# Other slots for totals, residuals and the gate transpose in two expert stages

### Which function is being tuned?

```python
t = t + _L0_ffn_ref(_ln_t(t), ...)      # first expert stage
#   probs = softmax(x @ gate_w + gate_b); top 2 of 16, renormalised -> dispatch
#   hidden = silu(x @ w1) * (x @ w2);  expert_out = hidden @ w3
#   out = sum over experts of expert_out * dispatch
...
t = t + _L1_ffn_ref(_ln_t(t), ...)      # second expert stage
#   top 2 of 8; xe = layernorm(x) * ln_g + ln_b
#   h = gelu(xe @ W1 + b1);  y = h @ W2 + b2;  out = weighted sum of the two
```

### What does the change do?

The numbers of some slots. In the SiLU stage the transpose of x, the copies out of it, the router, the steps of the choice, the tanh and the gates come one slot later, and the transpose of the gates and its copy two slots later. In the GELU stage the transpose of the first half's total comes one slot earlier and its residual two, and both come one slot earlier for the second half.

```diff
     if gelu:
         at_sum, at_centre, at_square, at_variance, at_norm = 1, 3, 4, 5, 7
         at_turn, at_high, at_router, at_top, at_tanh, at_gates = 14, (15, 16), 19, (20, 20, 20, 20), 23, 24
-        at_half, at_residual, at_channels, at_last, at_last_residual, at_columns = 23, 25, 27, 7, 8, 29
+        at_half, at_residual, at_channels, at_last, at_last_residual, at_columns = 22, 23, 27, 6, 7, 29
     else:
         at_sum, at_centre, at_square, at_variance, at_norm = 0, 1, 3, 5, 6
-        at_turn, at_high, at_router, at_top, at_tanh, at_gates = 10, (11, 13), 15, (16, 17, 18, 19), 21, 22
-        at_half, at_residual, at_last, at_last_residual, at_columns = 23, 24, 6, 7, 26
+        at_turn, at_high, at_router, at_top, at_tanh, at_gates = 11, (12, 14), 16, (17, 18, 19, 20), 22, 23
+        at_half, at_residual, at_last, at_last_residual, at_columns = 23, 24, 6, 7, 28
```

### What did one profiled run look like?

One profiled execution on the slowest core, in us unless ns is written; L12 is line 12 of the kernel. 1 busy time (PEld: TensorE's weight loads), 2 busy tenths in 40 slices (PEclk: granted clock), 3 DMA queues, 4 the chain that ended last, 5 costly groups with the idle time before them and its releaser, 6 DMA issues. The chain is left out here.

```text
span 4055.3 us, 85812 instructions
## 1 busy us (share of the span) xinstructions
PE 3646.2 (90%) x27552; PEld 1431.0 (35%) x27552; DVE 2559.0 (63%) x4657; ACT 1845.1 (45%) x3213; POOL 1687.5 (42%) x1762
## 2 busy tenths in 40 slices
PE   6999969888889888888899589999699999999998
PEld 3555523222223223222233244444333333333333
DVE  5888857777777777777778456666444444444443
ACT  3555534333333333333344222333266666666665
POOL 4555424343333344333344323333245455454443
PEclk9999989999999999999999899999899999999999
DMA  1111134344433344433344367777333333333332
GB/s 62 54 54 54 45 104 98 87 100 100 98 92 77 83 99 100 100 78 81 92 100 98 82 111 119 118 115 116 80 85 86 86 86 86 86 86 86 84 82 58
DMA packets 244174, 355.79 MB, mean 88 GB/s; under 512 B 131248, under 2 KB 138288, under 8 KB 243376
## 3 DMA queue, kind: packets, MB, share of 16 engines
q1 hardware_dynamic: 239408, 345.65, 38.8%
q10 hardware_dynamic: 4608, 8.39, 0.8%
HBM read 308.09 MB, written 45.83 MB: 87 GB/s over the span
## 5 line engine op out<-in xcount | busy, mean ns | idle before, releaser
L331 POOL TENSOR_TENSOR F_total<-F_total,F_weighted 128x512 f32<-128x512 f32 x640 | 812.3, 1269 | 1523.4 <-DVE F_weighted L547 1025.5
L676 PE MATMUL F_h_bank<-F_xs,F_w_hi 128*128 128x512 f16 x3072 | 1184.5, 386 | 48.9 <-DVE F_hidden L526 45.4
L677 PE MATMUL F_h_bank<-F_xs,F_w_lo 128*128 128x512 f16 x3072 | 1177.2, 383 | 0.0
L687 PE MATMUL F_o_bank<-F_hidden,F_w_out 128*64 128x512 f32 x4096 | 1060.8, 618 | 91.2 <-DVE F_hidden L526 90.4
L392 ACT ACTIVATE F_silu<-F_h_bank 128x512 f32<-128x512 f32 x1024 | 611.9, 598 | 948.3 <-PE F_h_bank L677 931.6
L526 DVE TENSOR_TENSOR F_hidden<-F_silu,F_h_bank 128x512 f32<-128x512 f32 x1024 | 694.0, 684 | 425.9 <-ACT F_silu L392 302.3
L388 ACT ACTIVATE F_hidden<-F_h_bank,F_b 128x512 f32<-128x512 f32 x1024 | 645.0, 684 | 318.7 <-PE F_h_bank L677 315.0
L676 PEld LDWEIGHTS F_h_bank<-F_xs,F_w_hi 128*128 128x128 f16 x3072 | 301.0, 98 | 821.5 <-ACT F_silu L392 297.7
L1523 DVE TENSOR_TENSOR C_products<-C_y_bank,C_t 128x512 f32<-128x512 f32 x512 | 318.0, 684 | 222.3 <-PE C_y_bank L1585 222.3
L687 PEld LDWEIGHTS F_o_bank<-F_hidden,F_w_out 128*64 128x64 f32 x4096 | 227.7, 136 | 574.7 <-issue 485.1
L677 PEld LDWEIGHTS F_h_bank<-F_xs,F_w_lo 128*128 128x128 f16 x3072 | 303.0, 99 | 251.0 <-issue 10.5
(11 more groups left out here) (173 smaller groups left out, 3816.1 us busy)
## 6 DMA issues: line engine op xcount, KB each, us to landing
F_gate_bc<-gate_rows SPq DMA_DIRECT2D x768, 256.0 KB, 6.7
C_windows<-padded SPq DMA_DIRECT2D x256, 152.0 KB, 5.7
A_x_cm<-in_x SPq DMA_DIRECT2D x64, 128.0 KB, 2.7
A_x_half<-in_x SPq DMA_DIRECT2D x64, 128.0 KB, 2.7
rows<-A_out SPq DMA_DIRECT2D x32, 256.0 KB, 2.0
F_x_ln<-rows SPq DMA_DIRECT2D x32, 256.0 KB, 11.5
F_x<-rows SPq DMA_DIRECT2D x32, 256.0 KB, 4.0
rows<-F_y SPq DMA_DIRECT2D x32, 256.0 KB, 4.2
```

The lines of the kernel that those rows point to most:

```text
L331: nc.gpsimd.tensor_tensor(total[:, c, :], total[:, c, :], weighted[:, k % 2, :], ALU.add).then_inc(added, 1)
L676: nc.tensor.matmul(dst, w_hi[m][:, w:w + 128], cols, start=True, stop=False)
L677: nc.tensor.matmul(dst, w_lo[m][:, w:w + 128], cols, start=False, stop=True).then_inc(h2_ready if m else h1_ready, 1)
L687: last = nc.tensor.matmul(o_bank[64 * e:64 * e + 64, g % 2, :], w_out[:, column(u), :], hidden[:, u % ring, :], start=n < 2, stop=n >= upp ...
```

### What were the times without the change?

| what | value |
|---|---|
| time, median of 3 runs | 4055.98 us (4048.92 to 4057.53) |
| profiled execution, its own time | 4057.09 us |
| span of the profile | 4055.3 us |
| TensorE matmuls busy | 3646.2 us, 90% |
| VectorE / ScalarE / GpSimd busy | 63% / 45% / 42% |
| mean granted TensorE clock | 0.973 of 2.4 GHz |
| 1000 to 1500 us (first expert stage) | TensorE busy 446.53 us, VectorE 371.16 us |
| 3200 to 3600 us (second expert stage) | TensorE busy 375.10 us, ScalarE 260.34 us |

### What was expected?

It took TensorE's queue to bound both expert stages. 0.05 and 0.26 us made 0.3 us a sample, some 10 us over 32 samples, plus a few us from loop turns: 4042 us from 4055.98, range 4012 to 4070.

### What happened to the run time?

Change in run time: -2.2%.

The changed kernel takes 3964.24 us (median of 4 runs, 3960.81 to 3966.77); the kernel before, 4053.44 us (4 runs, 4048.92 to 4057.53). The ratio is 0.978, 95% interval 0.9763 to 0.9797: 2.2% faster, some 89 us. The forecast was 4042 us with a range of 4012 to 4070, so the gain is over six times the 14 us forecast (4055.98 - 4042).

A forecast was written before the change was run, and what follows sets the result against it.

The forecast's parts named there:

- The loop turns: First expert stage: gate rows spread about 3 us later might shorten the turns (3.8 us each), worth a few us.
- The strongest way to slower: Loop turns: later spread collides harder, 2 us more in each of 16 turns, about 4078 us; slower given 0.20.
- The 0.92 us before the gate transpose: First expert stage: this TensorE wait per sample goes, but mostly returns as waits for hidden products; hardly 0.05 us won.
- The 0.26 us before the input transpose: First expert stage: the input transpose one slot later frees TensorE's wait of 0.26 us a sample, counted as won.
- The steps beside GpSimd's addition: First stage, VectorE: two-operand steps starting beside it take 1.40 us, not 0.28; one each in find_first and find_second, gates half.
- The second expert stage: No gain: its 1.07 us wait a sample, before the second half's y transpose, stays, as VectorE's residual ends no earlier.

### Why was the prediction wrong, and where it was right?

The main cause of the gain is the loop turn, the branch back to the start of the loop's body, once in two samples. Moving the gate transpose of the first expert stage from slot 25 to 27 starts the broadcast of the gate rows (4 MB for a sample) 2.9 us later against VectorE's arrival at that branch, so less of it is queued there: VectorE's pause at each of the 12 turns fell from 7.04 to 3.75 us, and what a turn costs from 7.6 us (59.22 us between two gate transposes with a turn, 51.63 without) to 1.9 us (52.88 and 50.97). That is 68 us in all; another 20 us are 0.66 us in each of 31 intervals, from the wait before the gate transpose. With that transpose moved alone the kernel took 3967.9 us against 4053.1; with everything but it, 4052.9. With only the start of the broadcast moved later, by 2.4 and by 5.2 us, it took 4008.5 and 3972.3 us; with the start left and the bytes halved, 3979.3 us.

- **The loop turns: the step that failed.** The prediction saw that the later broadcast "might shorten the loop turns", since fewer transfers are queued, and took "a few us" for it. It brought 68. The direction was right and the size off by an order of magnitude. It priced a turn at TensorE's wait of 3.8 us alone. The turn cost 7.6 us: on the mean 4.9 us of waits, and 2.7 us more with the clock, which behind the pause was at 1.2 GHz for 6.8 us. And it never worked out how the pause would move with the lead of the broadcast, though the trace of the kernel before had both: 5.8 us of lead and 7.09 us of idle time. The runs with full transfers show 0.92 us less idle time, on the mean, for each us less of lead.
- **The strongest way to slower** was that the later broadcast would collide harder with the turn, for 2 us more in each of 16 turns. It had the sign wrong: what counts is how much is queued at the turn, and a later start queues less. There are 12 turns, not 16; the first two and last four samples stand outside the loop.
- **The 0.92 us before the gate transpose: a second step that failed.** The prediction had VectorE as the limit there and most of the 0.92 us turn into a wait for hidden products, so that hardly 0.05 us of it was won in a sample. It did not: with the transpose moved alone, samples without a turn went from 51.63 to 50.68 us, all of the 0.92 us, which is 29 us over 31 intervals. TensorE's wait for hidden products before the output matmuls stayed at 2.61 us in such a sample.
- **The 0.26 us before the input transpose** did go, but won nothing: with all but the gate transpose changed the kernel stayed at a ratio of 0.9999 (0.9989 to 1.0009). In a sample without a turn the wait before the gate transpose grew from 0.92 to 1.22 us there, and the wait for hidden products from 2.61 to 2.97. With the whole change nine of the 12 samples without a turn take 50.56 us, but three take 52.2, with the clock at 1.2 GHz for 3.4 us; why it fell there is open. With the gate transpose moved alone all 12 take 50.7 us.
- **The steps beside GpSimd's addition.** Forecast: one step of find_first and one of find_second held up, the gates by half. In find_first it came so; the timeline of VectorE and of GpSimd in the changed kernel:

```profile
1200.21 1.34 DVE L483 TENSOR_TENSOR F_gate<-F_gate,F_top 128x128 f32<-128x128 f32 x1
1201.58 0.29 DVE L484 TENSOR_TENSOR F_gate<-F_gate,F_rank 128x128 f32<-128x128 f32 x1
...
1205.70 0.29 DVE L499 TENSOR_TENSOR F_gate<-F_gate,F_rank 128x128 f32<-128x128 f32 x1
...
1209.25 0.95 DVE L505 TENSOR_SCALAR F_top<-F_top 128x8 f32<-128x8 f32 x1
```

```profile
1200.14 1.26 POOL L331 TENSOR_TENSOR F_total<-F_total,F_weighted 128x512 f32<-128x512 f32 x1 [1.98 <-DVE F_weighted L547]
1208.91 1.27 POOL L331 TENSOR_TENSOR F_total<-F_total,F_weighted 128x512 f32<-128x512 f32 x1 [7.51 <-DVE F_weighted L547]
```

  L483 took 1.34 us beside the addition, L484 0.29 behind it. But L499, in find_second, ran in 0.29 us: the weighting of slot 20 writes the first term of a new total, and GpSimd adds nothing there; the gap from 1200.14 to 1208.91 shows it. That missed step is why find_second was forecast too dear. Of the gates, L505 took 0.95 us beside an addition, not 0.16, and the two steps behind it ran free; before, one of those took 1.40 us. The Trainium skill ("SBUF — State Buffer", section "Who interferes with whom") has it that a VectorE instruction with two SBUF inputs contends with a GpSimd instruction that reads SBUF. The trace agrees, with 1.34 against 0.29 us.
- **The second expert stage: nothing.** Right: from its first to its last gate transpose 1071.2 us before, 1072.6 after. The wait before the transpose of the second half's y is 32.9 us over the whole run in both, as VectorE's residual stands behind the same weighting.

What is inferred: that the 8 KB packet is VectorE's. The trace does not say whose instructions a packet of the instruction queue holds. But at each of the 12 turns of all seven traces one begins 2.1 to 2.6 us before VectorE goes on, whether VectorE idles 2.2 or 7.7 us. The Trainium skill ("Runtime: NRT & Kernel Launch", section "Instruction fetch mechanics") states that a taken branch whose target is not in the current window forces a DMA fetch of the target page, by a queue of the sequencer's own. The traces agree in that the packet comes on a queue apart from the broadcast's, at the turn. The delay lies ahead of the packet's start: 4.45 us behind VectorE's last product in the kernel before, 0.07 us with the broadcast 5.2 us later. What holds it up there stays open. So does why VectorE pauses and ScalarE and TensorE do not: at the turn looked at in the kernel before, ScalarE idled 1.46 us before its first SiLU behind the branch, against 1.38 us before that of slot 30. No kernel without the loop was run.

### What carries over to other kernels?

A loop's branch can cost an engine a DMA fetch of its instructions (here inferred, see above), and large transfers under way make the pause longer: look for an idle time once in each loop turn, and at what the DMA queues carry just then. The profile called the long pauses "issue"; the shorter ones, from 2.2 to 5.3 us, it put down to ScalarE or TensorE, though at the turns looked at these had been done before. Start such transfers so late that few are under way at the turn, as far as their readers allow, or make them smaller (here 5.2 us later was worth 2.0%). Price a pause of TensorE with the slow matmuls that follow it, not with the wait alone.

### What did the runs show of the hardware?

- VectorE's pause at a loop turn depends on the bytes queued: 7.04 us with 256 KB transfers started 5.8 us ahead, 3.13 us with 128 KB transfers started as early, 2.27 us with 256 KB transfers started 0.6 us ahead. The Trainium skill ("DMA: Bandwidth & Descriptors", section "Queues, rings and completion order") has each DMA engine take its queues in turn, a whole packet of one queue at a time. How long a lone packet waits by that rule hangs on how large the packets ahead of it are, which no trace here shows in those terms, so whether the delay of 4.45 us arises there is open.
- A one-input tensor_scalar of 128x8 elements took 0.95 us where it overlapped GpSimd's addition, against 0.16 us in the kernel before, where it began ahead of the addition.
- In the kernel before, a pause of about 4 us of a TensorE that had worked without a gap was followed by 6.8 us at 1.2 GHz at 11 of 12 turns, and by 3.4 us at one. With the broadcast 5.2 us later, or its bytes halved, the clock stayed at 2.4 GHz at all 12. In the changed kernel it did so at seven turns; at the other five, and in three samples between turns, it was at 1.2 GHz for 3.4 us.
